# Rearranging the loop of head groups in a 16-head cross attention

### Which function is being tuned?

```
q = split_heads(LN(x) @ W_Q.T);  k = split_heads(ctx @ W_K.T);  v = split_heads(ctx @ W_V.T)
scores = einsum('bhqd,bhkd->bhqk', q, k) / sqrt(8)
scores = where(mask == 0, -inf, scores)
weights = nan_to_num(softmax(scores, axis=-1))
x = x + merge_heads(einsum('bhqk,bhkd->bhqd', weights, v)) @ W_O.T
```

### Which lines change?

- The maximum rows move from rows 72-74 to 96-98, so the augmented matrices have 100 rows instead of 96 (memory for keys, and its transfers, too).
- `turn_maxima` makes 16 transposes (128 x 3 in, 3 x 128 out) whose output stands at partitions 96 to 98 in the order of `q_aug`. VectorE copies two 3 x 1024 pieces straight into `q_aug`, once a group; no transfer. The 16 transposes still run in each pass.
- The order in a pass is set by strings: X a score tile, M a maximum tile, P the products of the key tile before.
- `turn_maxima` comes after all score tiles of the pass, before the last products.
- The outputs of group g - 1 are turned (`turn_outputs`) at the end of group g, and normalised in group g + 1.

```diff
-    AUG = 96
+    TOP = 96
+    AUG = TOP + 4
...
-            def rows_of_maxima(g):
-                act.wait_ge(top_sb, count * g + 1)
-                act.dma_start(q_aug[ROWS:ROWS + 3, GH * g:GH * g + GH, :].rearrange("a h s -> a (h s)"),
-                              top_rows[:]).then_inc(top_in, 16)
...
+            def rows_of_maxima(g):
+
+                dve.wait_ge(top_ps, count * g + 1)
+                for j in range(GH):
+                    nc.vector.tensor_copy(q_aug[TOP:TOP + 3, GH * g + j, :],
+                                          bank[TOP:TOP + 3, 4 + j, :].bitcast(BF16)).then_inc(top_sb, 1)
...
-                if g >= 1:
-                    normalise(g - 1)
+                if g >= 2:
+                    normalise(g - 2)
...
             def turn_maxima():
-                nc.tensor.transpose(bank[0:3 * GH * T, 4, 0:P // 2].bitcast(BF16),
-                                    top_parts[:].rearrange("p a n -> p (a n)"), net.ident_b[:]).then_inc(top_ps, 1)
+                for j in range(GH):
+                    out = bank[TOP:TOP + 3, 4 + j, :].bitcast(BF16)
+                    for t in range(T):
+                        ins = nc.tensor.transpose(out[:, t * P:(t + 1) * P], top_parts[:, :, j * T + t], net.ident_b[:])
+                ins.then_inc(top_ps, 1)
+
+            ORDER = ("XXMXMXM", "MXXMPMXMX", "MXXMPXMX", "MXXMPMXMX", "MXXMPXX")
...
-                if g >= 1:
-                    turn_outputs(g - 1)
-                pe.wait_ge(top_in, 16 * (g + 1))
+                pe.wait_ge(top_sb, GH * g + 1)
...
+                    n = m = 0
+                    for kt in range(KTX):
+                        for unit in ORDER[kt]:
+                            if unit == "X":
+                                scores(n)
+                                n += 1
+                            if unit == "M":
+                                if g < G - 1:
+                                    next_maximum(m)
+                                m += 1
+                            if unit == "P":
+                                products(kt - 1)
+                    if g < G - 1:
+                        split = s + 2
+                        pe.compute_val(split)
+                        pe.wait_ge(padded, 3)
+                        pe.wait_ge(top_split, split)
+                        turn_maxima()
+                    products(KTX - 1)
                 if g >= 1:
                     turn_outputs(g - 1)
```

More of the change, by code:

```diff
@@ L828, in cross_attention_16 @@
         top_parts = sb("x_top_parts", [P, 3, GH * T], BF16)
-        top_rows = sb("x_top_rows", [3 * GH * T, P], BF16)
         inv = sb("x_inv", [P, 2, 4, 2 * GH])
@@ L846, in cross_attention_16 @@
         part_in = [sem(f"x_part_in{kt}") for kt in range(KTX)]
-        top_split, top_ps, top_sb, top_in = sem("x_top_split"), sem("x_top_ps"), sem("x_top_sb"), sem("x_top_in")
+        top_split, top_ps, top_sb = sem("x_top_split"), sem("x_top_ps"), sem("x_top_sb")
         top_reset, split_s = sem("x_top_reset"), sem("x_split")
@@ L955, in _ @@
                     if g < G - 1:
-                        slot_used = (s + count) * NM + (M0 - NM)
+                        slot_used = (s + count) * NM + (M0 - NM + 1)
                         sp.compute_val(slot_used)
@@ L995, in _ @@
             nc.gpsimd.memset(pad[:], 0.0).then_inc(padded, 1)
[L996 to L1000, removed]
+            nc.gpsimd.memset(stage_q[:, :, ROWS:TOP + 3], 0.0)
+            nc.gpsimd.memset(stage_q[:, :, TOP + 3:AUG], 1.0)
+            nc.gpsimd.memset(stage_k[:, :, :, ROWS:TOP], 0.0)
+            nc.gpsimd.memset(stage_k[:, :, :, TOP:TOP + 3], -1.0)
             nc.gpsimd.memset(zero[:], 0.0)
@@ L1065, in _ @@
                 nc.scalar.copy(q_aug[:AUG, h, :], bank[:AUG, h % 4, :].bitcast(BF16)).then_inc(qa_sb, 1)
-            def rows_of_maxima(g):
-                act.wait_ge(top_sb, count * g + 1)
-                act.dma_start(q_aug[ROWS:ROWS + 3, GH * g:GH * g + GH, :].rearrange("a h s -> a (h s)"),
-                              top_rows[:]).then_inc(top_in, 16)
-            rows_of_maxima(0)
             for g in range(G):
@@ L1082, in _ @@
                         nc.scalar.activation(probs[:, n % 8, :], bank[:, 1 + n % 3, :], ACT.Exp).then_inc(exp_done, 1)
-                if g + 1 < G:
-                    rows_of_maxima(g + 1)
                 if g >= 2:
@@ L1152, in _ @@
                 assert loop.n == steps
-                nc.vector.tensor_copy(stage_k[:, :, :, ROWS + 3:ROWS + 4],
+                nc.vector.tensor_copy(stage_k[:, :, :, TOP + 3:AUG],
                                       pad[:, bass.ds(i * KTX, KTX)].rearrange("p (k o u) -> p k o u", o=1, u=1)
@@ L1191, in normalise, with split_maxima @@
                 ins.then_inc(o_norm, 1)
-            def rows_of_maxima(split, turned):
+            def split_maxima(split):
                 split3(nc, split, top[:], [top_parts[:, a] for a in range(3)], top_rest[:]).then_inc(top_split, 1)
-                dve.wait_ge(top_ps, turned)
-                nc.vector.tensor_copy(top_rows[:], bank[0:3 * GH * T, 4, 0:P // 2].bitcast(BF16)).then_inc(top_sb, 1)
+            def rows_of_maxima(g):
[3 more added lines that the diff above has]
+                                          bank[TOP:TOP + 3, 4 + j, :].bitcast(BF16)).then_inc(top_sb, 1)
             dve.wait_ge(m_done, count * NM + M0)
-            rows_of_maxima(tail, 1)
+            split_maxima(tail)
+            rows_of_maxima(0)
             for g in range(G - 1):
                 nc.vector.memset(top[:], -LOW).then_inc(top_reset, 1)
-                if g >= 1:
-                    normalise(g - 1)
+                if g >= 2:
+                    normalise(g - 2)
                 dve.wait_ge(top_reset, g + 2)
@@ L1212, in _ @@
                         maximum(n, (s + count) * NM + (n + 1))
-                    found, turned = (s + count) * NM + (NM + M0), s + 2
+                    found, turned = (s + count) * NM + (NM + M0), s + 1
                     for value in (found, turned):
@@ L1217, in _ @@
                     dve.wait_ge(m_done, found)
[L1218 to L1221, removed]
+                    dve.wait_ge(padded, 3)
+                    dve.wait_ge(top_ps, turned)
+                    split_maxima(Chain(dve, split_s, s * 4))
+                rows_of_maxima(g + 1)
+            for g in range(G - 3, G):
+                normalise(g)
             for t in range(T):
@@ L1346, in turn_maxima @@
             def turn_maxima():
-                nc.tensor.transpose(bank[0:3 * GH * T, 4, 0:P // 2].bitcast(BF16),
-                                    top_parts[:].rearrange("p a n -> p (a n)"), net.ident_b[:]).then_inc(top_ps, 1)
+                for j in range(GH):
[4 more added lines that the diff above has]
+            ORDER = ("XXMXMXM", "MXXMPMXMX", "MXXMPXMX", "MXXMPMXMX", "MXXMPXX")
+            assert "".join(ORDER).count("M") == NM and "".join(ORDER).count("X") == NT_X
             pe.wait_ge(top_split, 1)
@@ L1355, in _, with scores, next_maximum, products @@
                 nc.tensor.matmul(bank[:, 0, :], zero[:, 0:P], zero[:], start=True, stop=False, skip_group_check=True)
+                pe.wait_ge(top_sb, GH * g + 1)
+                with pe.Fori(count * g, count * (g + 1)) as s:
+                    def scores(n):
+                        kt, j, b = n // 4, n // 2 % 2, n % 2
+                        if n % 4 == 0:
+                            there = s * 48 + 48
+                            pe.compute_val(there)
+                            pe.wait_ge(part_in[kt], there)
+                        if n == 2:
+                            pe.wait_ge(top_sb, GH * g + GH)
+                        used = s * NT_X + (EXP0 - 2 + n if n >= 3 else EXP0 - 1 + min(n, 1))
+                        pe.compute_val(used)
+                        pe.wait_ge(exp_done, used)
+                        out = bank[:, 1 + n % 3, :]
+                        nc.tensor.matmul(out, keys_x[:AUG, kt, j, :], q_aug[:AUG, GH * g + j, b * 512:(b + 1) * 512],
+                                         start=True, stop=False)
+                        nc.tensor.matmul(out, net.ident_b[:], bias_T[:, kt, b * 512:(b + 1) * 512],
+                                         start=False, stop=True).then_inc(x_ps, 1)
+                    def next_maximum(n):
+                        if n == 0:
+                            there = s * 16 + 16
+                            pe.compute_val(there)
+                            pe.wait_ge(keys_in, there)
+                            pe.wait_ge(top_sb, GH * g + GH)
+                        if n == 1 and g >= 2:
+                            pe.wait_ge(o_norm, g - 1)
+                        maximum(n, GH * (g + 1), (s + count) & 1, (s + count) * NM + (n + M0 - 1))
+                    def products(kt):
+                        done = s * NT_X + (EXP0 + 4 * kt + 4)
+                        pe.compute_val(done)
+                        pe.wait_ge(exp_done, done)
```

(10 more changed lines are left out.)

### What did one profiled run look like?

How to read it: one execution, slowest core, us unless ns; L and a number is a source line. 1 busy time by engine, 2 the same in 40 slices (tenths; PEclk the granted TensorE clock), 3 DMA queues, 4 the chain that set the end, 5 groups by cost and what they waited for, 6 DMA issues and landing times. The chain is left out here.

```text
span 1116.7 us, 20252 instructions
## 1 busy us (share of the span) xinstructions
PE 909.7 (81%) x6277; PEld 497.4 (45%) x6277; DVE 682.8 (61%) x1924; ACT 563.5 (50%) x983; POOL 253.2 (23%) x275
## 2 busy tenths in 40 slices
PE   5568899964678999999999994386689999999972
PEld 2444344333452332333232224136257777777861
DVE  8677788225666676677677506544355766666652
ACT  2656566742575555555555664241034654555541
POOL 9959985022000000000000001001001222222231
PEclk8868999975888999999999998679699999999995
DMA  3776653225567555655655320000100000000000
GB/s 113 170 150 180 196 163 100 75 91 192 182 218 195 157 147 139 163 149 146 166 147 143 105 57 20 6 23 10 38 1 1 1 3 4 3 2 3 4 3 5
DMA packets 90988, 102.46 MB, mean 92 GB/s; under 512 B 35736, under 2 KB 60252, under 8 KB 90396
## 3 DMA queue, kind: packets, MB, share of 16 engines
q1 hardware_dynamic: 90104, 101.26, 32.0%
q10 hardware_dynamic: 804, 0.20, 0.1%
HBM read 90.27 MB, written 10.96 MB: 91 GB/s over the span
## 5 line engine op out<-in xcount | busy, mean ns | idle before, releaser
L1121 DVE CUSTOM_DVE_ANT_0 bank<-bank,x_bias,x_top 128x640 f32<-128x640 f32 x256 | 212.1, 889 | 64.0 <-PE bank L1268 63.5
L1082 ACT ACTIVATE x_work<-bank 128x512 f32<-128x512 f32 x320 | 182.6, 600 | 122.9 <-PE bank L1372 115.3
L724 POOL TENSOR_SCALAR r_zero<-r_raw 128x1024 bf16<-128x1024 int32 (+1 forms) x56 | 139.9, 2517 | 20.4 <-DMA r_raw<-in_mask_Bx1xSxS_ik 15.3
L1370 PE MATMUL bank<-x_q_aug,x_keys_x 96*128 96x512 bf16 x320 | 123.6, 386 | 7.8 <-DMA x_q_aug<-x_top_rows 4.5
L1372 PE MATMUL bank<-x_bias_T,ident_b 128*128 128x512 bf16 x320 | 123.2, 385 | 0.0
L409 ACT ACTIVATE a_work<-bank 128x512 f32<-128x512 f32 (+3 forms) x192 | 85.3, 495 | 51.6 <-PE bank L651 40.9
L2199 PE MATMUL bank<-Z,d_probs_T 128*128 128x128 f32 x816 | 109.2, 276 | 2.1 <-DVE d_probs_T L2176 1.1
L1266 PE MATMUL bank<-x_keys_m,x_q_aug 96*128 x256 | 102.1, 401 | 6.5 <-DVE x_top L1121 3.0
L2295 PE MATMUL bank<-ZT,d_y_T 128*128 128x512 f32 (+1 forms) x208 | 101.7, 602 | 0.7 <-ACT d_y_T L1967 0.7
L2199 PEld LDWEIGHTS bank<-Z,d_probs_T 128*128 128x128 f32 x816 | 99.3, 192 | 4.1 <-DVE d_probs_T L2176 2.3
L2164 DVE CUSTOM_DVE_ANT_0 d_scores<-bank,d_zero 128x512 f32<-128x512 f32 (+1 forms) x104 | 69.2, 670 | 48.9 <-PE bank L2295 48.6
(11 more groups left out here) (378 smaller groups left out, 1499.5 us busy)
## 6 DMA issues: line engine op xcount, KB each, us to landing
r_raw<-in_mask_Bx1xSxS_ik SPq DMA_DIRECT2D x48, 512.0 KB, 3.8
x_bias_T<-scr_bias SPq DMA_DIRECT2D x80, 256.0 KB, 2.6
x_bias<-scr_mask SPq DMA_DIRECT2D x56, 320.0 KB, 3.2
x_raw<-in_mask_Bx1xSxS_ik SPq DMA_DIRECT2D x3, 2560.0 KB, 11.1
x_keys_x<-scr_k SPq DMA_DIRECT2D x80, 48.0 KB, 2.1
scr_k<-x_k_kept SPq DMA_DIRECT2D x14, 240.0 KB, 2.3
x_keys_m<-scr_k SPq DMA_DIRECT2D x14, 240.0 KB, 2.7
Z<-in_ctx SPq DMA_DIRECT2D x5, 640.0 KB
```

The lines of the kernel that those rows point to most:

```text
L724: nc.gpsimd.tensor_scalar(self.zero[:, slot, 0:b - a], self.raw[:, n % 3, 0:b - a], 0.0, None, ALU.is_equal).then_inc(self.marked, 1)
L1082: nc.scalar.activation(probs[:, n % 8, :], bank[:, 1 + n % 3, :], ACT.Exp).then_inc(exp_done, 1)
L1121: nc.vector.tensor_tensor_reduce(out=m_bank(n), in0=m_bank(n), in1=bias[:, qt, :], scale=1.0, scalar=top[:, at:at + 1], op0=ALU.add, op1=A ...
L1370: nc.tensor.matmul(out, keys_x[:AUG, kt, j, :], q_aug[:AUG, GH * g + j, b * 512:(b + 1) * 512], start=True, stop=False)
```

### What were the times without the change?

| what | value |
|---|---|
| time, median of 3 runs | 1117.92 us (1114.81 to 1118.64) |
| the profiled execution: its own time, its span | 1118.48 us, 1116.7 us |
| TensorE busy over the span | 909.7 us, 81% |
| the loop of groups | 341.9 to 666.9 us of the span |
| 468 to 510 us (one group): TensorE, VectorE, ScalarE busy | 40.84, 29.67, 23.79 of 42.00 us |
| granted clock in that stretch | 1.00 (0.93 in 338 to 384, 0.96 in 384 to 426) |
| start to start on TensorE in that loop: score tile, maximum tile, round of products | 0.44, 0.27, 0.97 us |
| an L1266 tile's start to the start of L1121 on it, VectorE idle | 0.58 us |

### What happened to the run time?

The kernel now needs 1.1% more time.

The changed kernel takes 1129.53 us (median of 4 runs, 1127.19 to 1132.03), against 1117.64 us (4 runs of the kernel before, beside it). The ratio is 1.0111, 95% interval 1.0078 to 1.0144: slower by 12.4 us, 8.7 to 16.1. The profiled execution took 1132.03 us, with a span of 1130.2 us.

What follows compares the result with a forecast made beforehand. The prediction took TensorE to bound the loop of groups. Passes +13 us, boundaries -9 and the last group with its later output turn +2 summed to +6 us: 1124 us, range 1113 to 1131.

Steps and rivals of the forecast that it cites:

- The direction: Whole kernel: slower than before, by +6 us; chances slower 0.62, within 0.3% 0.18, faster 0.2.
- The transposes: In each of 14 passes: 16 take 0.92 us where one took 0.17, adding 0.75 us of TensorE, 10.5 us.
- The order: Inside a pass: the new tile order leaves 2.0 us of waits against 1.7 before, so nothing is won.
- The rival: In the passes: products absorb all slot waits, a pass falls to 19.3 us, kernel near 1104 us; chance of faster 0.2.
- pass term: In 14 passes: each becomes 20.7 us instead of 19.8, 14 x 0.9 = +13 us.
- The boundaries: Between groups: of 2.2 us from last product to next score tile about 0.9 stays, 1.3 x 7 = 9 us saved.
- The last group and the end: Last group and the later turn of its outputs: about 2 us added.
- the sum: Whole kernel: +13 us for passes, -9 for boundaries, +2 for the last group and later turn, +6 us in all.

Runs made afterwards that it cites:

- both edits: The changed kernel with the old tile order in a pass and 2 transposes instead of 16 in each pass: 1112.87 us, ratio 0.9957.

### Why was the prediction right, and what it mis-sized?

**The direction and the cause.** The prediction was that the kernel gets slower (1124 us, 1113 to 1131), because the passes lose more than the boundaries between groups win. It measured 1129.5 us, near the upper end: the direction and the main terms held, but the forecast loss of 6 us is half of the measured 12.4. In the trace the 14 passes with maximum tiles lose 13.1 us and the seven boundaries win 7.7. The main cause is that loss in the passes, 19.86 to 20.84 us in a steady one. It is made by two parts of the change together: 16 transposes in place of one in every pass, and the new order of the tiles. With the old order put back and only 2 of the 16 transposes made, everything else kept, a pass takes 19.74 us, and the kernel 1112.9 us, ratio 0.9957 (0.9938 to 0.9977) to the kernel before. That kernel leaves seven of eight query tiles of each head unturned, so it is not usable, but it shows that the rest of the change, the rows copied in place without a transfer and the later turned outputs, is a gain.

**The transposes.** They were priced from a row of 107 transposes in 6.17 us: 16 in 0.92 us. They took 0.89 us. That each pass pays for them was right, though the turned rows are only used once a group. That it pays in full, 0.75 us more, holds only with the old order. There, going from 2 to 16 transposes costs 0.80 us a pass; in the new order it costs 0.46. In the new order two score tiles stand right before the last products, which need their exponentials. Without the transposes TensorE waits there for ScalarE instead. The Trainium skill's page "TensorE: Matmul & The Clock Gate", section "Part 4: PE-mode transpose", gives about 275 ns for one 128x128 bf16 transpose in a kernel. By that figure, taken as a price for each, 16 would be estimated at 4.4 us. The traces show 220 to 240 ns from start to end of one, near the page's figure, but 56 to 58 ns from start to start in a row, and that is the price.

**The order.** The prediction followed the rule that a maximum slot is free 1.0 us after VectorE starts on it, and found 2.0 us of waits in a pass against 1.7: nothing won. The trace agrees. A steady pass has 20 x 0.44 + 16 x 0.27 + 5 x 0.97 + 0.9 = 18.9 us of work in 20.84, so 1.9 to 2.0 us of waits. Where two maximum tiles meet at the seam of the first two key tiles, TensorE waits 0.17 and then 0.53 us; it waits 0.5 us at the end for the split of the maxima. The rest are 0.17 us at two later seams and 0.1 us ahead of the products, as forecast. The rival, that products between the maxima absorb the waits, was refuted: with the old order put back alone the kernel fell from a ratio of 1.0111 to 1.0059, and a pass from 20.84 to 20.54 us. What the order gains at the products in the middle of a pass it gives back at those two places. With 2 transposes the order costs more, 0.64 us a pass (20.38 against 19.74), because its end is then bare.

**The size of the pass term, partly luck.** The prediction wrote a pass of 20.7 us and +13 us for 14 of them. Its own terms give more: 19.8 + 0.75 for the transposes + 0.3 for the waits = 20.85 us, which is 14.7 us in all. A steady pass took 20.84 us, so the terms were right and the rounded sum was not. That the passes of the trace lose 13.1 us, like the +13, is a coincidence: in the trace before, one pass of the second group took 21.35 us instead of 19.9, because TensorE was granted the lower clock (1.2 GHz, a granted clock of 0.50) from 387 to 390 us, though it had been busy for 39.75 of the 40 us to 382. The trace after has no such stretch there. Without it the loss would be about 14.5 us by estimate (13.1 + 1.4), close to what the terms say.

**The boundaries.** The prediction let 1.3 us go at each of seven boundaries, 9 us won; it is 7.7. The steady boundary fell from 2.2 to 1.1 us, not to 0.9, and the boundary before the last group was only 1.4 us long before.

**The last group and the end.** About 2 us were set for them. The new order costs 1.4 us in the last group, two waits of 0.7 us for exponentials. Turning two groups' outputs behind one another at the very end costs 1.0 us: the second waits 1.04 us for VectorE to empty the bank. Together that is 2.4 us. TensorE at the end of the loop, after:

```profile
677.07 0.66 PE L1342 MATMUL bank<-ident,x_work 128*128 128x128 f32 x4
678.76 0.63 PE L1342 MATMUL bank<-ident,x_work 128*128 128x128 f32 x4 [1.04 <-DVE xn L1178]
680.33 1.24 PE L1431 MATMUL bank<-ident,xn 128*128 128x128 f32 x8 [0.94 <-DVE xn L1178]
681.66 3.41 PE L1438 MATMUL bank<-x_w_T,xT 128*128 128x128 f32 x16
```

and before:

```profile
667.58 0.66 PE L1343 MATMUL bank<-ident,x_work 128*128 128x128 f32 x4 [0.71 <-ACT x_work L1088]
669.18 1.09 PE L1410 MATMUL bank<-ident,xn 128*128 128x128 f32 x8 [0.94 <-DVE xn L1186]
670.51 2.09 PE L1417 MATMUL bank<-x_w_T,xT 128*128 128x128 f32 x16 [0.24 <-ACT xT L1091]
```

The sums of the last group were turned 0.7 us after the last products before (667.58); now those of the group before come first, at once, and the last ones 1.7 us later (678.76).

**What the sum missed.** The prediction's +6 us stand against a measured +12.4 (8.7 to 16.1). The loop of the trace has +6.8 and the later turned outputs +1.0, so 4.6 us lie elsewhere. If the low-clock stretch is taken out of the trace before, the loop has +8.2, and about 3 us lie elsewhere.

Part of that is a term that the prediction put at nothing: the transfers ahead of the loop, with 100 rows in place of 96. A store of 96 rows of keys mostly has 14 to 16 packets under way at once, and the last starts 1.03 us after the first. One of 100 rows has 9 or 10 under way, and it takes 1.65 to 1.69 us. The last stores pile up, and the loop's first load is issued only when all have landed. From the issue of the last store to that load it is 5.5 us before and 6.4 us after. In the four other kernels with 100 rows it is 6.9 to 7.9 us. The longest, 7.9, is also found in the kernel before with 100 rows, the load of the next keys waiting for one more tile, and nothing else changed. So the delay comes with the rows and not with the new order or the transposes. Its size, 0.9 to 2.4 us, rests on a single trace with 96 rows. The times neither show nor exclude it: that kernel measured 1.0009 (0.9986 to 1.0033) times the kernel before.

The rest stays open. The loop begins 3.4 us later in the trace after, of which the stores explain 0.9. Behind the loop, part of the stretch ran at the lower clock (1.3 us in this trace, but not in each kernel with the same work). The three trial kernels that keep the rest of the change (with 2 transposes, with the old order, and with both) lie 3 to 5 us over what their loops and the 1.0 us add up to; there the stores explain 1.4 to 2.4.

### What carries over to other kernels?

Before moving small work from a transfer to an engine, ask how often each is done: a transfer once a group was replaced by 15 more transposes in every pass, on the engine that bounds the loop. When work of different kinds is interleaved, follow each kind's own ring (here two PSUM slots, free 1.0 us after the reader starts) over the whole cycle, seams and the end included; an order that removes waits in the middle can put them there. Count what a few more rows do to the transfers as well: with 100 rows instead of 96, fewer packets ran at once, and a store took 60% longer and not 4%. And test such parts together as well as one by one: here each undone alone saved 6.1 us of the loop, both together 16.8. A kernel that makes the 16 transposes only in the last pass of each group, where the result is used, was not tried.

### What did the runs show of the hardware?

The copy of three partitions of 1024 bf16 values from PSUM takes VectorE as long as that of 96 or 100 partitions, 0.69 us each in the traces before and after.

A store of 96 rows of 2560 bytes mostly had 14 to 16 packets under way at once, one of 100 rows 9 or 10. From the start of its first packet to that of its last it took 1.02 to 1.03 us with 96 rows and 1.65 to 1.69 us in five kernels with 100.

The clock behind the loop differed between kernels whose work there is the same. Windows from the end of the loop to the next layer, before and after (stretch, its length, then for TensorE, its weight loads, VectorE, ScalarE and GpSimd the busy us and instructions, then the granted clock, the share of the DMA engines and GB/s):

```profile
667.00:675.00 8.00, 4.38 (x33) 3.75 (x34) 3.36 (x16) 2.33 (x4) 0.73 (x2) 1.00 0.00 0
```

```profile
677.00:687.00 10.00, 6.08 (x37) 5.02 (x34) 4.00 (x18) 2.02 (x4) 0.26 (x1) 0.83 0.00 0
```

A mean of 0.83 means that part of the stretch was at the lower of the two levels (1.2 GHz) and part at 2.4. The 16 matmuls of the output projection took 3.41 us at it against 2.09. TensorE had been over 90% busy for 300 us in both, and then had gaps of 1.04 and 0.94 us after the change and of 0.71 and 0.94 before. It is not the change alone: with one transpose per head, and with both edits, the gaps are the same as after the change and the projection took 2.09 us; with the old order alone it took 3.28. What decides it was not found.
